# Per-token head attention on VectorE: one tile per instruction, and two

**Trace summary.** The page is one execution under the profiler, slowest core; times in us unless marked ns, Lnnn a source line. Parts: engine busy times, 40 slices in busy tenths (PEclk is TensorE's granted clock), DMA queues, the critical chain, the costliest instruction groups (busy, mean ns, idle before and its releaser), DMA issues.

```text
span 1598.8 us, 25717 instructions
## 1 busy us (share of the span) xinstructions
PE 1316.2 (82%) x8174; PEld 1076.9 (67%) x8186; DVE 828.6 (52%) x2347; ACT 449.4 (28%) x1130; POOL 288.1 (18%) x307
## 2 busy tenths in 40 slices
PE   5877578577469897999977877868699999999997
PEld 3544354344347677888855655656588999999996
DVE  2238868868866767122255757575752222222222
ACT  2626326326322323111223232323221111111111
POOL 2000012012020002000224244451521111111111
PEclk9788767768769999999988988988889999999998
DMA  9994023023066276898501001010468988888984
GB/s 342 354 291 128 0 79 128 0 80 127 0 235 216 96 281 243 301 302 296 195 4 36 14 27 54 27 40 1 171 240 311 324 312 310 322 313 307 328 312 148
DMA packets 116319, 291.53 MB, mean 182 GB/s; under 512 B 8192, under 2 KB 90528, under 8 KB 101024
## 3 DMA queue, kind: packets, MB, share of 16 engines
q1 hardware_dynamic: 106032, 273.00, 48.6%
q0 software_dynamic: 10224, 17.77, 4.4%
HBM read 218.84 MB, written 71.90 MB: 182 GB/s over the span
## 4 chain that ended last, share of the span: by engine, by line
PE 51%; issue 20%; DVE 12%; POOL 8%; DMA 4%; ACT 3%; SPq 2%; DVEq 0%; POOLq 0%; ACTq 0%
PE bank L847 47%; POOL expert_rows_in L2922 3%; DMA work<-in_moe 3%; DVE work L2539 2%; DVE stats L1802 1%; ACT work L1481 1%; PE bank L946 1%; POOL rstd L2887 1%; DVE x_stream L2539 1%; PE bank L1194 1%; PE bank L1153 1%; ACT norm_cols L1621 1%; POOL work L2965 1%; DVE extra L2042 1%; DVE mean_var L1806 1%
## 5 line engine op out<-in xcount | busy, mean ns | idle before, releaser
L847 PE MATMUL bank<-norm_cols,work 128*128 128x128 f32 x3424 | 424.1, 278 | 19.2 <-DMA work<-in_moe 10.7
L847 PEld LDWEIGHTS bank<-norm_cols,work 128*128 128x128 f32 x3424 | 413.9, 194 | 33.7 <-issue 21.2
L1796 DVE TENSOR_TENSOR extra<-bank,span 128x256 f32<-128x256 f32 x202 | 85.1, 424 | 375.7 <-ACT span L1580 375.7
L847 PE MATMUL bank<-work,extra 128*128 128x256 f32 x808 | 208.3, 382 | 0.0
L1580 ACT ACTIVATE span<-bank 128x256 f32<-128x256 f32 x202 | 77.6, 384 | 431.8 <-PE bank L847 431.8
L847 PEld LDWEIGHTS bank<-work,extra 128*128 128x128 f32 x808 | 139.4, 192 | 10.9
L3068 POOL DMA_INDIRECT out_x<-att_rows,slot_token x39 | 60.7, 1557 | 341.5 <-ACT att_rows L1590 287.3
L847 PE MATMUL bank<-norm_cols,weights 128*128 128x128 f32 (+2 forms) x480 | 105.4, 382 | 17.2 <-ACT norm_cols L1621 11.0
L2887 POOL TENSOR_TENSOR rstd<-var_eps,neg_half 128x4 f32<-128x4 f32 x18 | 18.3, 1019 | 506.2 <-DVE var_eps L1808 506.2
L847 PEld LDWEIGHTS bank<-norm_cols,weights 128*128 128x128 f32 x480 | 80.2, 226 | 36.2 <-ACT norm_cols L1621 16.6
L847 PE MATMUL bank<-weights,norm_cols 128*128 128x512 f32 (+1 forms) x192 | 88.3, 608 | 8.3 <-ACT norm_cols L1621 5.5
(11 more groups left out here) (362 smaller groups left out, 2002.9 us busy)
## 6 DMA issues: line engine op xcount, KB each, us to landing
work<-in_moe SPq DMA_DIRECT2D x38, 2048.0 KB, 8.1
work<-in_moe SPq DMA_DIRECT2D x70, 1024.0 KB, 9.0
expert_rows_in<-zero SPq DMA_DIRECT2D x3, 5590.0 KB, 46.4
expert_rows_in<-zero SPq DMA_DIRECT2D x3, 5504.0 KB, 36.4
expert_rows_out<-zero SPq DMA_DIRECT2D x3, 5504.0 KB, 22.6
work<-in_moe SPq DMA_DIRECT2D x31, 512.0 KB, 5.7
weights<-in_moe SPq DMA_DIRECT2D x8, 1024.0 KB, 5.5
att_cols<-expert_rows_in SPq DMA_DIRECT2D x39, 130.0 KB
```

Of the source, the lines that this page charges most:

```text
L847: return pe.matmul(o, l, r, start=a, stop=z)
L1796: return dve.tensor_tensor(o, a, b, op)
```

**Starting point.**

| what | value |
|---|---|
| median of 3 runs | 1601.06 us (1600.97 to 1605.77) |
| profiled execution, span | 1598.8 us |
| PE (matmul) busy | 1316.2 us, 82% |
| DVE (VectorE) busy | 828.6 us, 52%, 2347 instructions |
| ACT (ScalarE) busy | 449.4 us, 28% |
| POOL (GpSimd) busy | 288.1 us, 18% |

**Reference program.**

```python
def _L1_xattn_ref(q, k, v):          # q = layernorm(x), k = v = ctx
    qh = q.reshape(B, S, 16, 16); kh = ...; vh = ...
    scores = jnp.einsum('bsqd,bskd->bsqk', qh, kh) / math.sqrt(16)
    mask = jnp.tril(jnp.ones((16, 16), dtype=bool))
    scores = jnp.where(mask, scores, NEG_INF)
    attn = jax.nn.softmax(scores, axis=-1)
    return jnp.einsum('bsqk,bskd->bsqd', attn, vh).reshape(B, S, D)
x = x + _L0_xattn_ref(_layernorm(x), ctx, ctx, ...)
x = x + _L0_ffn_ref(_layernorm(x), ...)
x = x + _L1_xattn_ref(_layernorm(x), ctx, ctx)
x = x + _L1_ffn_ref(_layernorm(x), ...)
```

**Change tried.** Products and sums of the second layer's attention take two tiles in one instruction. Queries, scores, probabilities and results are kept by block of four heads, probabilities without the columns that the mask removes (640 columns for four tiles' block rows in place of 1024). The masked columns of the scores hold -1e30 from a fill, and the mask is added to the 4 x 4 diagonal blocks alone. The scale of the scores moves into the variance of the query's normalisation (times 16 before the power -1/2). The product buffers grow to 2048 columns; one covers `kT`, the other all of `SPAN`. The counts of pieces are set anew, and the last group has a second fill of 1024 columns.

```diff
-L1_FRONT, L1_STEPS, L1_TAIL, L1_SHIFT = 14, (4, 3, 4, 3, 3, 3, 3, 3), (4, 4), 6
+L1_FRONT, L1_STEPS, L1_TAIL, L1_SHIFT = 8, (2, 2, 2, 2, 2, 1, 2, 2), (2, 2), 6
...
-        PRD = [PRDA[:, :], SPAN[:, 8:16, :].rearrange("p h k -> p (h k)")]
+        PRD = [PRDK[:, :], SPAN[:, :, :].rearrange("p h k -> p (h k)")]
...
-        def score_products(tt, dst, t, k):
+        def score_products(tt, dst, part, two, k):
-            return tt(dst.rearrange("p (h k d) -> p h k d", h=4, d=HD), rep(q[:, 4 * k:4 * k + 4, :], nk, 2), rep(kv[:, 0:nk, :], 4), ALU.mult)
+            q = rows16(part)[:, k, two[0] - lo:two[-1] - lo + 1, :].rearrange("p t (h d) -> p (t h) d", h=4)
+            kv = CG2[:, two[0]:two[-1] + 1, 0:nk * HD]
+            return tt(dst.rearrange("p (a k d) -> p a k d", k=nk, d=HD), rep(q, nk, 2), rep(kv, 4, 2), ALU.mult)
...
-                def scale():
+                def mask():
                     settle()
-                    d(dve.scalar_tensor_tensor(sbv, sv, float(HD) ** -0.5, rep(causal16[:, :, :].rearrange("p h k -> p (h k)"), n), ALU.mult, ALU.add))
+                    diagonal = bass.AP(scores.tensor, scores.offset, [scores.ap[0], [64 * n + 4, 4], [H, 4 * n], [1, 4]])
+                    d(tt(diagonal, diagonal, rep(causal4[:, 0:4 * n, :], 4), ALU.add))
...
                 def shift():
                     settle()
-                    tt(prob, prob, bc(MX16[:, head], H), ALU.subtract).then_inc(sem("shifted16"), 1)
+                    for k in range(4):
+                        rows = scores16(part)[:, k, :, :, :].rearrange("p t h k -> p (t h) k")[:, :, 0:PAIRBLK[k]]
+                        i = tt(block16(part, k).rearrange("p t (h k) -> p (t h) k", h=4), rows, bc(heads(MX16, k), PAIRBLK[k]), ALU.subtract)
+                        if k < 3:
+                            d(i)
+                    i.then_inc(sem("shifted16"), 1)
 
                 def total():
+                    settle()
                     dve.wait_ge(sem("probs16"), shifts)
-                    d(dve.tensor_reduce(MX16[:, head], prob, AX, ALU.add))
+                    for k in range(4):
+                        d(dve.tensor_reduce(heads(MX16, k), block16(part, k).rearrange("p t (h k) -> p (t h) k", h=4), AX, ALU.add))
...
-                for t in part:
-                    own(t, score_products, score_sum)
-                pieces += [scale, largest, shift, "shifted", total, inverse]
-                for t in part:
-                    own(t, value_products, value_sum)
+                for two in twos:
+                    own(two, score_products, score_sum)
+                pieces += [mask, largest, shift, "shifted", total, inverse]
+                for two in twos:
+                    own(two, value_products, value_sum)
...
                 late = Pieces(layer1_pieces(last, 2 * last + 1, GROUPS, LATE))
+                d(dve.memset(EXTRA[:, 0:1024], -1e30))
                 routed_start(late.some)
                 for g in range(GROUPS):
                     routed_pairs(g)
-                    late.some(4)
+                    late.some(2)
...
-                        late.some(5 if j == EARLY_AT[2][0] else 0)
-                late.some(6)
+                        late.some(3 if j == EARLY_AT[2][0] else 0)
+                late.some(3)
```

More of the change, by code:

```diff
@@ L158 @@
 END = "end"
-STEPS = {"phase1": 142,  "moe3": 14, "last": 16}
+STEPS = {"phase1": 116,  "moe3": 14, "last": 16}
 def build(nc, ins, out):
@@ L322, in build @@
         causal = sb("causal", [P, P])
-        causal16 = sb("causal16", [P, H, H])
+        causal4 = sb("causal4", [P, 4 * T, 4])
         row_bias = sb("row_bias", [P, 6, D])
@@ L350, in build @@
         NA = sb("norm_rows_layer1", [P, T, D])
-        PRDA = sb("products_dve", [P, 4 * H * HD])
+        PRDK = sb("products_dve", [P, 2 * 4 * H * HD])
+        PRDA = PRDK[:, 0:4 * H * HD]
         PAR = sb("head_parity", [P, 2])
@@ L356, in build @@
         cT = sb("ctx_cols", [P, KC, T * P])
-        kT = sb("k_cols", [P, KC, T * P])
+        kT = PRDK[:, 4 * H * HD:2 * 4 * H * HD].rearrange("p (c n) -> p c n", c=KC)
         qT = sb("q_cols", [P, KC, T * P])
@@ L365, in build @@
         SPAN = sb("span", [P, H, P])
-        PRD = [PRDA[:, :], SPAN[:, 8:16, :].rearrange("p h k -> p (h k)")]
-        NQ = SPAN[:, 0:8, :].rearrange("p h k -> p (h k)").rearrange("p (t n) -> p t n", t=T)
+        PRD = [PRDK[:, :], SPAN[:, :, :].rearrange("p h k -> p (h k)")]
         EXTRA = sb("extra", [P, 3072])
@@ L449, in build, with scores16, probs16, block16 @@
         HT0 = BIG[:, 9472:10240].rearrange("p (b n) -> p b n", b=3)
-        S16 = EXTRA[:, 0:1024].rearrange("p (t h k) -> p t h k", t=T, h=H)
-        S16b = EXTRA[:, 1024:2048].rearrange("p (t h k) -> p t h k", t=T, h=H)
-        O16 = EXTRA[:, 2048:3072].rearrange("p (t n) -> p t n", t=T)
+        def scores16(part):
+            n, lo = len(part), part[0]
+            return EXTRA[:, 256 * lo:256 * (lo + n)].rearrange("p (b t h k) -> p b t h k", b=4, t=n, h=4)
+        def probs16(part):
+            n, lo = len(part), part[0]
+            return EXTRA[:, 1024 + 160 * lo:1024 + 160 * (lo + n)]
+        def block16(part, k):
+            n = len(part)
+            at = 16 * n * (k * (k + 1) // 2)
+            return probs16(part)[:, at:at + 4 * n * PAIRBLK[k]].rearrange("p (t m) -> p t m", t=n)
+        def rows16(part):
+            n, lo = len(part), part[0]
+            return EXTRA[:, 2048 + 256 * lo:2048 + 256 * (lo + n)].rearrange("p (b t m) -> p b t m", b=4, t=n)
         DIAG = 2 * E * E + E
@@ L545, in build, with value_products @@
         yrows = ys_dram.rearrange("(a p r) d -> a p (r d)", p=P, r=ZCHUNK)
-        def score_products(tt, dst, t, k):
-            nk = PAIRBLK[k]
-            q = NQ[:, t, :].rearrange("p (h d) -> p h d", h=H)
-            kv = CG2[:, t, :].rearrange("p (k d) -> p k d", k=H)
-            return tt(dst.rearrange("p (h k d) -> p h k d", h=4, d=HD), rep(q[:, 4 * k:4 * k + 4, :], nk, 2), rep(kv[:, 0:nk, :], 4), ALU.mult)
[L555 to L559, removed]
+        def score_products(tt, dst, part, two, k):
+            nk, lo = PAIRBLK[k], part[0]
+            q = rows16(part)[:, k, two[0] - lo:two[-1] - lo + 1, :].rearrange("p t (h d) -> p (t h) d", h=4)
+            kv = CG2[:, two[0]:two[-1] + 1, 0:nk * HD]
+            return tt(dst.rearrange("p (a k d) -> p a k d", k=nk, d=HD), rep(q, nk, 2), rep(kv, 4, 2), ALU.mult)
+        def value_products(tt, dst, part, two, k):
+            nk, lo = PAIRBLK[k], part[0]
+            probs = block16(part, k)[:, two[0] - lo:two[-1] - lo + 1, :]
+            vt = CG2D[:, two[0]:two[-1] + 1, :].rearrange("p t (d k) -> p (t d) k", k=H)[:, :, 0:nk]
+            return tt(dst.rearrange("p (a h k) -> p a h k", h=4, k=nk), rep(probs, HD, 2), rep(vt, 4, 2), ALU.mult)
         block = ctx.enter_context(nc.Block())
@@ L1548, in exps16 @@
             def exps16(count, part=range(T)):
-                rows = EXTRA[:, 1024 + 256 * part[0]:1024 + 256 * (part[-1] + 1)]
+                rows = probs16(part)
                 act.wait_ge(sem("shifted16"), count)
@@ L1796, in tt, with norm_stats @@
                 return dve.tensor_tensor(o, a, b, op)
-            def norm_stats(src, eps, which=range(T), stream="", ST=ST, MV=MV, VE=VE):
+            def norm_stats(src, eps, which=range(T), stream="", ST=ST, MV=MV, VE=VE, times=None):
                 lo, hi = which[0], which[-1] + 1
@@ L1807, in norm_stats @@
                 settle()
-                dve.tensor_scalar(VE[:, lo:hi], MV[:, lo:hi, 1], eps, None, ALU.add).then_inc(sem("variance" + stream), 1)
+                if times is None:
+                    dve.tensor_scalar(VE[:, lo:hi], MV[:, lo:hi, 1], eps, None, ALU.add).then_inc(sem("variance" + stream), 1)
+                else:
+                    dve.tensor_scalar(VE[:, lo:hi], MV[:, lo:hi, 1], eps, times, ALU.add, ALU.mult).then_inc(sem("variance" + stream), 1)
             def norm_apply(src, dst, count, last=None, which=range(T), stream=""):
@@ L2006, in routed_start @@
                 d(tt(EO, EO, cmpb[:, :], ALU.mult))
-                some(4)
+                some(3)
                 ps, b = full(jg, 0, ("gt",))
@@ L2036, in routed_end, with score_sum, value_sum @@
                 evacuated(jg, 0, ("dn",))
[L2038 to L2043, removed]
+            def score_sum(part, two, k, products):
+                nk, lo = PAIRBLK[k], part[0]
+                to = scores16(part)[:, k, two[0] - lo:two[-1] - lo + 1, :, :].rearrange("p t h k -> p (t h) k")[:, :, 0:nk]
+                return dve.tensor_reduce(to, products.rearrange("p (a k d) -> p a k d", k=nk, d=HD), AX, ALU.add)
+            def value_sum(part, two, k, products):
+                nk, lo = PAIRBLK[k], part[0]
+                to = rows16(part)[:, k, two[0] - lo:two[-1] - lo + 1, :].rearrange("p t (h d) -> p t d h", h=4)
```

(49 more changed lines are left out.)

**After the run.** New time over old: 1.0023, so close to no change.

| kernel | median | runs | ratio to before |
|---|---|---|---|
| before | 1601.94 us | 16, from 1598.96 to 1609.48 | 1 |
| after | 1606.45 us | 16, from 1599.24 to 1610.97 | 1.0023, 95% interval 1.0013 to 1.0034 |

The change makes the kernel slower by 3.7 us by the ratio (0.23% of 1602; the two medians lie 4.5 us apart), where 3 us faster was forecast. So the totals of two profiles say nothing here; stretches of the traces do.

The account below looks back on a forecast made before the run. VectorE was taken to set the end of each turn, TensorE idling for the second layer's normalised rows. Gains of 0.5 and 0.2 us a turn gave 2 us over three turns, plus 1 us in the last group: 1598 us, 1591 to 1604.

Parts of the forecast that it names:

- VectorE loses nearly 4 us of work a turn: Second layer's attention, three first-phase turns: 3 us less from paired products and sums, 0.8 us from the smaller mask.
- Eight steps over two tiles: VectorE's products and sums in the second layer's attention: two tiles in about 11.4 us instead of 12.2 us.
- The shift and the sum in four instructions each: VectorE's attention work: four instructions each on 640 columns instead of one on 1024, counted about even.
- the long tail of steps behind the third tile's attention rows: VectorE, third tile's attention rows to final division: 22.8 us becomes 22.3 us, 0.5 us gained a turn.
- the rest, between the maxima: VectorE work saved between score maxima, where it waits on TensorE anyway, mostly becomes idle time; 0.2 us a turn gained.
- the strongest way to a slower kernel: After the fifth score unit, longer steps make maxima, later gates, 1 us late: 1605 us; slower by over 0.3% had 0.17.
- 2 us of gain: Three first-phase turns together, from 0.5 us a turn in the tail and 0.2 us between the maxima.
- the last group would give 1 us: Last group's attention, worked between gates of routed and early tiles: 1 us gained, the added 1024-column fill counted small.

**Why the prediction was wrong.**

**The cause.** Two tiles in one instruction double the longest step from 1.2 to 2.3 us, and the new counts put such steps in front of small operations of VectorE that TensorE waits for: the row maxima of its score units, and the gates by which the routed rows are scaled. In the traces VectorE takes its instructions in the order of the program, so a maximum or a gate comes late by whatever is ahead of it: before, the sixth pair of maxima stood behind steps of 0.4, 1.0 and 0.7 us, and now behind sums of 1.7 and 2.3 us. With one tile in an instruction and the old counts, and the rest of the new layout kept, the kernel took 1597.01 us, a ratio of 0.9956 (0.9939 to 0.9972) where the whole change has 1.0023. So the pairing and its counts together make the loss, and the new layout does not. Exchanging two counts in the first phase, so that a 2.3 us sum no longer stands before the sixth maxima, with every instruction as in the change, gave 1.0001 (0.9990 to 1.0012), with the three turns that carry this work at 362.5 us where the traces of the change have 366.6 to 369.3 us; this is the order of the steps alone. Taking the last group one tile at a time as well gave 0.9964 (0.9946 to 0.9982). How much of the loss in the last group is the pairing and how much the counts was not separated.

**That VectorE loses nearly 4 us of work a turn** held: VectorE is busy for 277.7 us of the three turns in place of 289.1 us, 3.8 us less a turn. Eight steps over two tiles take 11.56 us for 12.2 us (11.4 us was forecast), and the mask 0.42 us for 1.22 us. The shift and the sum in four instructions each, counted as even, give back 0.4 us (1.03 and 1.00 us for 1.23 and 1.21 us). The last group gave much less, as the busy time of the whole program fell by 12.1 us. A product of 2048 columns takes 2.29 us and one of 512 columns 0.69 us. The Trainium skill (VectorE: DVE Perf Modes, "The TRN2 errata — SBUF-src ops pay a fixed extra latency per instruction") gives (N + 151) / 0.96 ns for a float32 addition of two tensors of N columns, 2291 and 691 ns. The trace agrees, for products.

**That the long tail of steps behind the third tile's attention rows would shrink by 0.5 us** held within 0.2 us: 22.5 us for 22.8 us, as the new counts leave as much work there as the old.

**That the rest, between the maxima, would bring 0.2 us a turn** is the step that failed. It had treated the eight waits of VectorE on TensorE (12.9 us in all) as slack common to all score units, while each unit has its own. After the fifth unit 2.0 us of steps and in the middle turn 1.19 us of wait stood before the sixth maxima, and 3.9 us took their place. The distance from the fifth to the sixth maxima went from mostly 3.2 us to 5.1 us in every turn, and behind the late maxima of the middle turn VectorE idled 3.65 us. The same was written down as the strongest way to a slower kernel, 1 us late in each turn, to end at 1605 us, and then given too little weight: 0.17 for slower by over 0.3%. Over the three turns the three traces with the new form there show 366.6, 369.1 and 369.3 us against 366.0 and 366.8 us without it: a loss of 1.9 us on the mean, where 2 us of gain were counted. The normalised rows came 0.9 us later a turn on the mean. The two old traces differ by 1 us a turn in this themselves, so the size of this loss is rough; that the order of the steps costs time is shown by the turns of 362.5 us, in two traces, once two counts are exchanged.

**That the last group would give 1 us** failed too, in sign, and it had no working behind it: 139.4 to 140.6 us in three traces with the new form, 138.0 and 138.2 us in two with the old, a loss of 1.8 us. The two losses make 3.7 us, and 3.7 us were measured; with traces of one kernel that differ by over 2 us this agreement is luck.

**The clock makes such delays dearer.** In the first group of routed rows TensorE needs four gates, small products of VectorE, one by one. With the change it idled 1.41, 0.86 and 0.16 us between them, and the granted clock of the next stretches was 0.69, a mix of 2.4 and 1.2 GHz, where it had been 1.00 before; 32 matmuls took 5.67 us for 3.79 us. They took 5.31 to 5.67 us in the four traces in which the last group has two tiles in a step, and 3.79 us in the four in which it has one. The Trainium skill (TensorE: Matmul & The Clock Gate, "Part 1: The HAM clock gate (the "warmup" mystery)") has the gate at those two levels, and the moment of its change different from run to run in one and the same kernel. The traces agree on the levels, with stretches at 1.00 and at 0.50 of full speed and mixes of the two. The length of what lies ahead of the change's first effect is in line with the second: in two traces of the changed kernel it ended at 111.7 and 113.1 us, and in two kernels that have the same steps of TensorE there at 110.1 us (granted clock 0.87 from 18 to 110 us) and 114.4 us (0.81).

**What stays open.** The one-tile kernel in the new layout gains 7 us (0.44% of 1604), of which its trace shows 0.3 us in the turns and 1.4 us in the last group. The trace doesn't show the rest: the expert tiles and the third phase behind them, whose code is untouched, take 980.9 us in it for 980.4 us before, and over the eight traces this part takes 977.5 to 988.1 us. In the same way the whole change lies 0.67%, nearly 11 us, above this kernel, and the turns and the last group together account for 3.7 and 7.6 us of it in the two traces of the change. Where the rest of either difference arises, and why, stays open.

**What to carry to other kernels.**

When work is woven into an engine's idle times, the piece's length matters as much as their sum: compare each piece with the wait of its own gap, not with all waits together. A merged instruction saves its fixed cost once (0.08 us a step here, 12.2 to 11.56 us over eight steps), and can cost its whole length where a small instruction that feeds another engine stands behind it. After a merge, set the counts by durations and not by halving them, and use short pieces between the operations that another engine takes one by one.

**What the runs showed of the hardware.**

Behind idle times of 1.41 and 0.86 us of TensorE the granted clock of the next stretches read 0.69, in a place where it had read 1.00 without them, and 32 matmuls took 5.3 to 5.7 us for 3.79 us in four traces out of four. A program on a single core, with nothing changed, spread from 1593.68 to 1607.56 us in 29 runs, 0.9%; effects of 0.2% were better read from stretches between two marks of several traces than from totals.
